# Part of K's projection moved from the prologue into the attention stage, with normalisation and transposes shared out anew

**Trace summary.** How to read it: one execution, slowest core, us unless ns; L and a number is a source line. 1 busy time by engine, 2 the same in 40 slices (tenths; PEclk the granted TensorE clock), 3 DMA queues, 4 the chain that set the end, 5 groups by cost and what they waited for, 6 DMA issues and landing times.

```text
span 650.2 us, 21607 instructions; the slowest of 8 cores (640.8 to 650.2 us)
## 1 busy us (share of the span) xinstructions
PE 589.0 (91%) x8264; PEld 357.5 (55%) x8264; DVE 336.5 (52%) x667; ACT 571.9 (88%) x678; POOL 174.4 (27%) x214
## 2 busy tenths in 40 slices
PE   1899996999999999999998999999999997988874
PEld 1799984556566566555454555545455443444443
DVE  3798741452332332346678767767666545553110
ACT  2587654799999999999999999999999997999995
POOL 2464412220000000002153443635333342241110
PEclk9999999799999999999999999999999998999998
DMA  8989607741110211144596779779766565612220
GB/s 237 284 246 267 205 11 92 190 110 26 45 38 20 51 26 26 45 114 91 138 218 148 185 164 210 194 154 201 172 151 179 149 169 125 139 35 65 78 71 17
DMA packets 110948, 82.70 MB, mean 127 GB/s; under 512 B 38016, under 2 KB 100480, under 8 KB 110848
## 3 DMA queue, kind: packets, MB, share of 16 engines
q1 hardware_dynamic: 108352, 77.61, 46.7%
q0 software_dynamic: 2352, 3.67, 3.7%
q10 hardware_dynamic: 144, 0.03, 0.0%
HBM read 55.61 MB, written 14.68 MB: 108 GB/s over the span
## 4 chain that ended last, share of the span: by engine, by line
PE 68%; ACT 9%; issue 7%; DVE 7%; DMA 5%; POOL 2%; SPq 1%; DVEq 0%; ACTq 0%; POOLq 0%
PE sT L1019 18%; PE O L1052 17%; PE sT L943 8%; ACT eT L900 8%; PE pm L910 7%; PE pm L914 7%; PE pm L992 7%; DMA qS<-qring 2%; DMA w8s<-wk 2%; DVE amx L789 1%; PE O L929 1%; DMA xqT<-xqb 1%; DVE on L857 1%; POOL x L749 1%; PE pm L929 1%
## 5 line engine op out<-in xcount | busy, mean ns | idle before, releaser
L900 ACT ACTIVATE eT<-sT 128x1024 bf16<-128x1024 f32 (+1 forms) x576 | 499.6, 996 | 25.9 <-PE sT L1019 22.9
L1052 PEld LDWEIGHTS O<-v_aug,eT 128*128 128x128 bf16 x4224 | 146.0, 98 | 92.6 <-issue 91.2
L1052 PE MATMUL O<-v_aug,eT 128*128 128x65 bf16 x4224 | 179.3, 195 | 5.8 <-DVE Wv L845 2.8
L1019 PE MATMUL sT<-xnT,kT 64*128 64x512 bf16 (+3 forms) x672 | 109.4, 371 | 15.3 <-ACT eT L900 14.8
L749 POOL TENSOR_SCALAR x<-x,rstd,nmr 128x1024 f32<-128x1024 f32 x32 | 48.3, 1510 | 182.6 <-DMA x<-x 182.6
L1019 PE MATMUL sT<-qS,kT 64*128 64x512 bf16 (+1 forms) x240 | 71.6, 360 | 7.4 <-DMA qS<-qring 5.1
L992 PE MATMUL pm<-w8s,xqT 128*128 128x512 bf16 x256 | 70.9, 382 | 4.6 <-DVE v_aug L807 3.4
L1019 PEld LDWEIGHTS sT<-xnT,kT 64*128 64x128 bf16 x672 | 29.0, 93 | 79.2 <-issue 73.3
L1019 PE MATMUL sT<-qring,kT 64*128 64x512 bf16 x240 | 71.9, 361 | 0.7 <-ACT eT L900 0.7
L840 DVE RECIPROCAL linv<-O 128x4 f32<-128x4 f32 x64 | 11.6, 182 | 114.9 <-PE O L1052 114.6
L910 PE MATMUL pm<-Wv,xnT 128*128 128x128 bf16 x960 | 66.2, 219 | 2.5 <-DVE qring L803 1.4
(11 more groups left out here) (60 smaller groups left out, 489.9 us busy)
## 6 DMA issues: line engine op xcount, KB each, us to landing
x<-x SPq DMA_DIRECT2D x42, 512.0 KB, 5.0
out<-on SPq DMA_DIRECT2D x46, 256.0 KB, 3.3
xst<-x SPq DMA_DIRECT2D x22, 512.0 KB, 6.4
xres<-xr SPq DMA_DIRECT2D x32, 256.0 KB, 4.7
on<-out SPq DMA_DIRECT2D x21, 256.0 KB, 5.0
qS<-qring SPq DMA_DIRECT2D x40, 64.0 KB, 2.4
out<-Wv SPq DMA_DIRECT2D x10, 256.0 KB, 3.6
xnT<-xnT SPq DMA_DIRECT2D x24, 64.0 KB, 3.1
```

Source lines behind the costliest of these rows:

```text
L900: a.activation(eT[u % NE][:, span], sT[u % 3][:, span], AF.Exp).then_inc(s_exp, 1)
L1019: ins = t.matmul(sT[u % 3][:, at:at + 512 - q0], kT[64 * up:64 * up + 64, h, 2 * s + unit, :], rhs[64 * up:64 * up + 64, q0:512], start=Tr ...
L1052: ins = t.matmul(O[:, 65 * it:65 * it + 65], eT[(2 * n + blk // 2) % NE][:, o:o + 128], v_aug[:, 4 * s + blk, h, :], start=(s == 0 and blk ...
```

**Timings so far.**

| What | Value |
|---|---|
| measured time, median of 3 | 653.42 us (652.34 to 654.75) |
| span of the profiled execution (slowest core; cores 640.8 to 650.2) | 650.2 us |
| busy: TensorE / ScalarE / VectorE / POOL | 589.0 / 571.9 / 336.5 / 174.4 us |
| prologue, 20 to 40 us: TensorE, ScalarE, POOL busy of 20 us; DMA | 18.47, 14.88, 10.40; 255 GB/s |
| prologue, 90 to 100 us: TensorE busy of 10 us; DMA | 10.00; 15 GB/s |
| last wait of a `kT` scatter, then first exchange of queries issued | 100.58 us, 101.75 us |
| idle of ScalarE for scores between 97 and 125 us | 8.6 us in 4 waits, longest 5.6 us |
| POOL `rstd` / `nmr` / `vpe`, mean of one | 570 / 267 / 237 ns |
| 150 to 290 us: exponentials; TensorE's value and query products | 137.0 us (163); 34.1 us (480), 24.4 us (89) |

**Computes.**

```python
xn = _layernorm(x, axis=-1)
qkv = jnp.einsum('bsd,de->bse', xn, qkv_weights)        # 16 heads of 64
q = transpose(pre_q, (0, 2, 1, 3)).reshape(-1, S, Dh)
v = transpose(pre_v, (0, 2, 1, 3)).reshape(-1, S, Dh)
k = transpose(pre_k, (0, 2, 3, 1)).reshape(-1, S, Dh)   # reshaped, not transposed back
a = softmax(causal(q @ k.T / sqrt(Dh)))
s = (a @ v) merged over heads
x_scale = max(amax(|xn|), 1e-6) / 127
g = silu((round(xn / x_scale) @ weight_q.T) * x_scale * weight_scale + bias)
x = x + s * g
```

**Modification.**

- K's channels are split: channel groups 0 to 9 of 16 (5/8) stay in the prologue, `kk` now 160 columns wide; groups 10 to 15 (3/8) become 16 groups `("k", g)` of two row tiles each, products of 96 columns through `pm`, due from step 40 on, 3.4 steps apart. The first step that reads a key block above the split waits for all of them. VectorE scatters them. `wk` is stored in the new order in two inputs; `w8` is loaded when the last of them is done, and the int8 layer waits too.
- Normalising: POOL takes tiles 1, 2, 3 of 4, ScalarE tile 0; the bf16 tiles have 4 buffers, x has 7. POOL's small operations handle two tiles at a time from tile 4 on.
- Copying transposes: ScalarE takes tiles 0, 1, 3 of 4, VectorE tile 2.
- The two early queries come before the two early v groups, and their exchange is issued in the prologue. The wait that held the later weights back until then is gone. Preparing the int8 layer's first inputs moves from step 0 to step 76.

```diff
-NX = 6
+NX = 7
+NXB = 4
...
+SPLIT = 10
+WA, WB = 16 * SPLIT, 16 * (16 - SPLIT)
+LATE_K = (40, 3.4)
+POOL_NORM = (1, 2, 3)
+ACT_COPY = (0, 1, 3)
...
-EARLY = {9: ("v", 0, 0), 10: ("v", 1, 0), 12: ("q", 1, 0), 13: ("q", 2, 0)}
+EARLY = {9: ("q", 1, 0), 10: ("q", 2, 0), 12: ("v", 0, 0), 13: ("v", 1, 0)}
...
-AT = {2: [("wv", 0)], 3: [("wq", 0)], 6: [("wv", 1)], 8: [("wq", 1)]}
-REST = [("hold",), ("cst",), ("wv", 2), ("wq", 2), ("w8",), ("wv", 3), ("wq", 3)]
+AT = {2: [("wq", 0)], 4: [("wv", 0)], 6: [("wkb",)], 8: [("wq", 1)], 10: [("wv", 1)]}
+REST = [("cst",), ("wv", 2), ("wq", 2), ("wv", 3), ("wq", 3)]
...
+PREPARE = 76
...
-                if last[0] == "q":
-                    add(("swap",) + last[1:])
+            swap = last
...
+            if 2 * j + 8 < NT:
+                add(("small", 2 * j + 8, 2))
+            ahead("load", 2 * j + 13)
+            if swap and swap[0] == "q":
+                add(("swap",) + swap[1:])
...
+        for g in range(self.NT // 2):
+            groups.append((LATE_K[0] + LATE_K[1] * g, 0, ("k", g)))
...
+            if 2 * s + 2 > SPLIT:
+                for g in range(self.NT // 2):
+                    finish(("k", g))
...
-            elif e[0] == "hold":
-                g.wait_ge(s_swap[0], 32)
...
+            elif e[0] == "norm" and normer(e[1]) == "pool":
+                i = e[1]
+                if i >= NXB:
+                    g.wait_ge(s_tr, i - NXB + 1)
+                g.wait_ge(s_nmr, i + 1)
+                g.tensor_scalar(xnb[i % NXB][:], xst[i % NX][:], rstd[:, i:i + 1], nmr[:, i:i + 1],
+                                ALU.mult, ALU.add).then_inc(s_xn["pool"], 1)
...
+            elif e[0] == "k" and e[2] == 7:
+                g, b = e[1], plan.bank(*e[:2])
+                v.wait_ge(s_bank, b + 1)
+                v.tensor_copy(kd[:, :, 2 * SPLIT:32, 4 * g:4 * g + 4], pm[:, 0:4 * WB].rearrange(
+                    "p (m h n) -> p h n m", m=4, h=NH)).then_inc(s_free, 1)
...
+            elif e[0] == "tr" and copier(e[1]) == "act":
+                i = e[1]
+                c, j = i // 4, i % 4
+                a.wait_ge(s_tr, i + 1)
+                a.activation(xnT[:, c, :, 128 * j:128 * j + 128],
+                             trb[i % 2][:].bitcast(BF16).rearrange("p (k f) -> p k f", k=8),
+                             AF.Copy).then_inc(s_xT["act"], 1)
...
-                a.activation(kd[:, :, 2 * i:2 * i + 2], sT[i % 2][:, 0:512].rearrange(
-                    "p (m n) -> p n m", m=2), AF.Copy).then_inc(s_sca, 1)
+                a.activation(kd[:, :, 0:2 * SPLIT, 2 * i:2 * i + 2], sT[i % 2][:, 0:2 * WA].rearrange(
+                    "p (m h n) -> p h n m", m=2, h=NH), AF.Copy).then_inc(s_sca, 1)
...
-                                sT[i % 2][64 * h:64 * h + 64, 256 * m:256 * m + 256],
+                                sT[i % 2][64 * h:64 * h + 64, WA * m:WA * m + WA],
                                 xnT[:, c, k, 128 * j + 64 * m:128 * j + 64 * m + 64],
-                                Wk[:, k, 256 * h:256 * h + 256], start=(k == 0), stop=(k == 7))
+                                WkA[:, k, h, :, :], start=(k == 0), stop=(k == 7))
...
+            elif e[0] == "k":
+                g, part = e[1:]
...
+                i, m = 2 * g + part // 4, part // 2 % 2
+                col = 128 * (i % 4) + 64 * m
+                at = WB * (part // 2)
+                for k in range(4 * (part % 2), 4 * (part % 2) + 4):
+                    for h in (0, 1):
+                        ins = t.matmul(pm[64 * h:64 * h + 64, at:at + WB], xnT[:, i // 4, k, col:col + 64],
+                                       WkB[:, k, h, :, :], start=(k == 0), stop=(k == 7))
...
+                if 2 * s + 2 > SPLIT and not late:
+                    late.append(n)
+                    t.wait_ge(s_free, 1 + max(plan.bank("k", k) for k in range(NT // 2)))
```

More of the change, by code:

```diff
@@ L32 @@
 CALM = 150
-DUE = {1: 110, 2: 130, 5: 150, 3: 170, 6: 190, 4: 210, 7: 230, 0: 250}
+DUE = {1: 116, 2: 134, 5: 153, 3: 172, 6: 191, 4: 211, 7: 230, 0: 250}
+SPLIT = 10
[3 more added lines that the diff above has]
+ACT_COPY = (0, 1, 3)
 PREP = (7.0, 3.0, 2.8, 2.6, 1.5)
@@ L77, in __init__ @@
             kind = e[0]
-            if kind in ("q", "f", "v") and e[-1] < 7:
+            if kind in ("q", "f", "v", "k") and e[-1] < 7:
                 continue
-            key = e[:-1] if kind in ("q", "f", "v") else e
-            for name in (kind,) + (("bank",) if kind in ("q", "f", "v") else ()):
+            key = e[:-1] if kind in ("q", "f", "v", "k") else e
+            for name in (kind,) + (("bank",) if kind in ("q", "f", "v", "k") else ()):
                 self.place[name, key] = count.get(name, 0)
@@ L92, in first_part @@
         NT, add = self.NT, self.seq.append
[L93 to L99, removed]
+        for e in (("load", 0), ("load", 1), ("wk",), ("load", 2), ("load", 3), ("load", 4), ("load", 5), ("load", 6),
+                  ("stats", 0), ("small", 0, 1), ("norm", 0), ("stats", 1), ("small", 1, 1), ("norm", 1),
+                  ("cast", 0), ("tr", 0), ("tr", 1), ("cast", 1), ("load", 7), ("load", 8),
+                  ("stats", 2), ("small", 2, 1), ("norm", 2), ("stats", 3), ("small", 3, 1), ("norm", 3),
+                  ("kk", 0), ("kk", 1), ("scat", 0), ("scat", 1), ("tr", 2), ("tr", 3),
+                  ("stats", 4), ("stats", 5), ("small", 4, 2), ("kk", 2), ("norm", 4), ("norm", 5), ("scat", 2),
+                  ("load", 9), ("load", 10), ("stats", 6), ("stats", 7), ("small", 6, 2),
+                  ("load", 11), ("load", 12)):
             add(e)
@@ L123, in first_part @@
             ahead("stats", 2 * j + 8)
-            ahead("load", 2 * j + 12)
+            if 2 * j + 8 < NT:
[3 more added lines that the diff above has]
+                add(("swap",) + swap[1:])
         if last:
@@ L228, in free @@
                 c = g[1] // 4
+                if st.get("kdone", 0) < self.NT // 2:
+                    return False
                 if any(e[0] == "th" for _, e in later) or tiles[st["fdone"]] != g[1]:
@@ L271, in advance @@
             seq.append(g + (k,))
-            st["pe"] += 0.2165
+            st["pe"] += 0.17 if g[0] == "k" else 0.2165
             st["k"] += 1
@@ L279, in advance @@
                     timed.append((st["pe"] + 2.2, ("swap",) + g[1:]))
+                elif g[0] == "k":
+                    st["kdone"] = st.get("kdone", 0) + 1
+                    if st["kdone"] == self.NT // 2:
+                        timed.append((st["pe"] + 1.0, ("w8",)))
                 elif g[0] == "f":
@@ L425, in pace @@
             return min(most, 8.0)
-        prepare(0.0)
-        prepare(1.0)
         credit = 0.0
@@ L451, in second_part @@
             move(n)
+            if n == PREPARE:
+                prepare(st["pe"])
+                prepare(st["pe"] + 1.0)
             emit(st["pe"])
@@ L490, in build_program @@
     wq_h = nc.dram_tensor("wq", [NH // 2, 128, D], F32, kind="ExternalInput").ap()
-    wk_h = nc.dram_tensor("wk", [D, DL], F32, kind="ExternalInput").ap()
+    wk_h = nc.dram_tensor("wk", [128, 16 * WA], F32, kind="ExternalInput").ap()
+    wkb_h = nc.dram_tensor("wkb", [128, 16 * WB], F32, kind="ExternalInput").ap()
     wv_h = nc.dram_tensor("wv", [NH // 2, 128, D], F32, kind="ExternalInput").ap()
@@ L513, in build_program @@
     xnT = sb("xnT", [128, NC, 8, TC], BF16)
-    Wq = sb("Wq", [128, NH // 2, 8, 128], BF16)
-    Wv = sb("Wv", [128, NH // 2, 8, 128], BF16)
+    Wqv = sb("Wqv", [128, 2, NH // 2, 8, 128], BF16)
+    Wq, Wv = Wqv[:, 0], Wqv[:, 1]
     w8s = sb("w8s", [128, 8, DL], BF16)
@@ L523, in build_program @@
     bnst = sb("bnst", [128, 2, 12], F32)
-    vpe = sb("vpe", [128, 2], F32)
+    vpe = sb("vpe", [128, 4], F32)
     rstd = sb("rstd", [128, NT], F32)
@@ L542, in build_program @@
     first = ExitStack()
-    Wk = sb("Wk", [128, 8, DL], BF16, first)
     xst = [sb(f"xst{i}", [128, D], F32, first) for i in range(NX - 2)] + x2
-    xnb = [sb(f"xnb{i}", [128, D], BF16, first) for i in range(2)]
+    xnb = [sb(f"xnb{i}", [128, D], BF16, first) for i in range(NXB)]
     first.close()
-    wkst = [w.bitcast(F32).rearrange("p (k f) -> p k f", f=DL)
-            for w in (Wq[:].rearrange("p q k f -> p (q k f)"), w8s[:].rearrange("p k f -> p (k f)"))]
+    wkst = Wqv[:].rearrange("p w q k f -> p (w q k f)").bitcast(F32)
+    wk = w8s[:].rearrange("p k f -> p (k f)")
+    WkA = wk[:, 0:16 * WA].rearrange("p (k a h n) -> p k a h n", k=8, a=2, h=NH)
+    WkB = wk[:, 16 * WA:16 * DL // 2].rearrange("p (k a h n) -> p k a h n", k=8, a=2, h=NH)
     eT = [sb(f"eT{i}", [128, 1024], BF16) for i in range(NE)]
@@ L566, in build_program @@
     gB = [xnT[:, GATES[c][0], GATES[c][1]:GATES[c][1] + 4, :] for c in range(NC)]
+    kd = kT[:].rearrange("p h t (e m) -> p h (t e) m", m=G)
     sT = [ps(f"sT{i}", [128, 1024], F32) for i in range(3)]
@@ L577, in build_program @@
     s_wkc = [sem("dve_wk"), sem("pool_wk")]
+    s_wkb = sem("wk_late_in")
```

(104 more changed lines are left out.)

**Predicted.** TensorE was taken to bound the part up to the first softmax step, ScalarE the steady stage. 653.4 - 16 (prologue) - 7 (exchange) + 4 (late products) = 634 us, 8 times in 10 between 626 and 644.

**After the run.** The edit cost 4.6% of the run time.

The changed kernel takes 684.78 us (median) against 653.42 us: the ratio is 1.046, 95% interval 1.042 to 1.050. It is slower by some 31 us, where 19 us less were forecast.

A forecast was written before the change was run, and what follows sets the result against it.

The forecast's parts named there:

- TensorE's slack: Steps 40 to 95: most of some 26 us of late K products should fit there, at 4 us charged.
- pipelined latency: Steady stage, 150 to 200 us: TensorE's 49.35 busy us of 50 was said to count pipelined latencies.
- the bound: Steady stage: it belongs to ScalarE, whose 576 exponentials take 499.6 us, 48.8 of 50 us busy between 150 and 200.
- my 16: Prologue: the first softmax step was to come 16 us earlier, at about 86 us instead of 102.
- the two limits that I named: Prologue: POOL's normalising (up to 1.51 us a tile) and x's arrival (238 GB/s) hold a tile near 1.9 us.
- 7 us from issuing the exchange: After the first softmax step: about 7 of the 12.4 us that the exchange of queries holds the chain go.
- the other side: Steps 40 to 95 and prologue: TensorE full, 26 us and more land, prologue near old length; about 660 us; slower 0.03.
- The other half of that rival: Steps 40 to 95: narrow products are bound by their weight loads, so all 26 us and more land; slower 0.03.

**Why the prediction was wrong.**

**The main cause: TensorE had almost no room where the products were put.** The 3/8 of K's products that the change moved into the attention steps (late K below) I sized at 26 us and took for work that mostly fits into TensorE's slack; I charged 4 us, and waved away TensorE's 49.35 busy us of 50 as pipelined latency. The products themselves were sized well: in the trace of the kernel after, 64 of them, 32 pairs, hold the chain of waits for 1.55 us, 48 ns a pair and 25 us in all.

```profile
197.82 1.55 PE pm L1058 x64
```

But 25.1 us of other products, spread over the same steps with all of K in the prologue and not one instruction in another order, lengthened these steps by 23.8 us, 95% of their time. Late K lengthened them by 19.4 us (148.0 to 167.4). Putting all of K back into the prologue, with the rest of the change left in, took the kernel from 684.8 to 658.2 us, and these steps back to 147.3. The products' time isn't all there is to it: with the order kept and three quarters of the late products left out, steps 10 to 95 still took 158.2 us, 10.9 more than with all of K in the prologue, where the products that were left make 6.1 us at 48 ns a pair (an estimate). So the new order and the waits of its extra groups have some cost of their own there; how they share the 20 us with the products' time is open.

The evidence stood in the trace of the kernel before. Its steps 10 to 95 on the profiled core (TensorE, weight loads, VectorE, ScalarE, POOL; clock, DMA share, GB/s), and the lines that share out the chain of waits between 145 and 280 us:

```profile
128.20:276.40 148.20, 144.93 (x2171) 88.75 (x2169) 50.34 (x134) 143.28 (x171) 4.75 (x4) 1.00 0.18 45
...
by line: PE sT L1019 30.0%; PE O L1052 29.2%; PE pm L910 19.3%; PE pm L914 15.0%; ACT eT L900 4.6%; issue 1.8%; ACTq L899 0.1%
```

TensorE's four lines hold 93.5% of the chain, ScalarE 4.6%. ScalarE was 97% busy as well, and I read that as the bound; TensorE led, and ScalarE was close behind it. The same stretch with a part of K late, and then with the extra products and no late K:

```profile
116.00:284.00 168.00, 163.77 (x3129) 109.31 (x3137) 60.38 (x154) 145.26 (x170) 10.30 (x9) 1.00 0.22 52
```

```profile
124.70:295.70 171.00, 167.20 (x2500) 108.60 (x2513) 52.38 (x136) 145.87 (x170) 7.00 (x6) 1.00 0.20 46
```

ScalarE's work is 143 to 146 us each time; the length follows TensorE, with 3.3 to 4.2 us between its busy time and the stretch in all three. The Trainium skill, "Perfetto Trace Analysis", section "Identifying the Most-Contended Engine", would judge TensorE's headroom by MFU (the share of peak FLOP/s) and the busy share of its weight loads, and not by the busy share of its products. By the weight loads there was room (88.75 of 148.20 us, 60%); the run with extra products says there was next to none, and the measurement decides.

How ScalarE loses is seen in its waits: for scores it waited 22.0 us in 40 pieces in these steps after the change, the longest 1.3 us.

```profile
ACT eT L971 <- PE sT L1109: 22.0, 40, 1.3
```

**A second loss that I didn't see at all: steps 190 to 264, 19.8 us.** The forecast had no term for these steps. After the change neither engine is full there: TensorE and ScalarE are each busy for 138.27 of 163.4 us on the profiled core. With all of K in the prologue 14.7 us of it go; with the order kept and three quarters of the late products left out, it stays at 158.2 us against 161.4; with all late products in another order it is gone (144.6), but then steps 95 to 190 take 13.7 us more and the kernel still 685.9 us. So it belongs to one order of the instructions, which late K brought about. Three pieces of five steps each, from steps 195, 225 and 235 on, hold 15 of the 19.8 us (14.9, 12.9 and 18.1 us, where they took 9.6, 9.6 and 11.4). The largest stall, on the chain of waits between 568 and 575 us:

```profile
568.59 4.62 DMA xqT<-xqb
...
573.31 0.06 DVE xqb L859
...
573.91 0.19 DVE linv L905
...
574.19 0.06 DVE on L910
```

and the waits of the two engines there (start us, us, what, idle before it and who ended it):

```profile
573.31 0.69 DVE L859 TENSOR_SCALAR xqb<-x 128x1024 bf16<-128x1024 f32 x1 [6.44 <-DMA xqT<-xqb]
...
574.73 0.91 PEld L1142 LDWEIGHTS O<-v_aug,eT 128*128 128x128 bf16 x16 [6.03 <-issue]
574.76 1.04 PE L1142 MATMUL O<-v_aug,eT 128*128 128x65 bf16 x16 [5.57 <-DVE on L910]
```

VectorE stands in order behind an input of the int8 layer whose one buffer is still being transposed by DMA, and the normalisation of a head, for which TensorE waits, stands behind that. TensorE is idle for 5.6 us here, for 5.6 to 6.0 us at this place on each of the eight cores, and its clock falls (below). Why the total came out alike in two orders with the loss in different stages isn't settled: about 25 us of products cost 36 us after step 0 in the one (582.2 against 546.3 with all of K early) and 34 in the other, and what beyond the products' own time is stalls and what is clock I can't share out.

**The prologue gained 7.1 us, not 16.** I expected a pair of 160 columns to take 77 ns, and it does (1.23 us for 16). I then let a tile take 1.9 us instead of 2.3, by POOL's normalising and by the arrival of x. That is 12.8 us over 32 tiles, so 3 of my 16 had no source from the start. Between the ends of K's products of tile 8 and of tile 27 (41.4 and 86.7 us) a tile took 2.4 us, before the change 2.6 (41.6 to 90.2). Both stretches hold two groups of early queries or values of some 1.9 us each; without these it is 2.2 and 2.4, so a tile gained 0.2 us and not 0.4. The first nine tiles gained 0.2 us in all. Neither of the two limits that I named set the pace alone: POOL normalised a tile in 1.19 us, not 1.51, and was busy for 14.01 of 20 us between 60 and 80 us; VectorE waited for x for only 2.5 us between 40 and 90 us, while SyncE's loads waited for a free buffer of x for 43.2 us between 20 and 90 us. No engine is full between 60 and 80 us: TensorE 17.43, POOL 14.01, VectorE 12.49 and ScalarE 11.37 of 20 us, DMA 0.87. The chain between 40 and 90 us, before and after:

```profile
by line: PE sT L943 72.8%; PE O L929 11.1%; PE pm L929 8.9%; PE sT L910 7.6%
```

```profile
by line: PE sT L1015 39.7%; issue 15.5%; PE O L1001 11.1%; PE pm L1001 7.8%; PE sT L985 6.7%; DVE bnst L834 5.1%; PE sT L981 3.8%; POOL xnb L803 3.3%; ACT xnb L936 2.5%; POOL rstd L792 1.4%; POOL nmr L796 0.9%; DVE mv L837 0.6%; ACT qring L
```

Before, it was TensorE alone; after, TensorE's lines hold 69%, 15.5% is issue (time without a wait that the profile shows), and the rest goes through every other engine in turn. Giving normalisation to POOL and copies to ScalarE brought no gain that shows: with the old sharing and narrow K products step 0 starts at 98.2 us, with the new sharing at 96.4, 97.9 and 98.6 us in three executions of the same prologue. So the gain of the prologue itself is known to about 2 us only. That the hand-over from engine to engine sets the pace is read from this chain and wasn't tested by itself. The clock fell in the gaps too: the cores stood at 1.2 GHz for 8.5 us of the prologue on average, before the change never.

**The exchange of queries gained 1.8 us, not 7.** I expected 7 us from issuing the exchange of the queries' halves during the prologue. It is gone from the chain, as forecast, but I sized it by one core. The 12.4 us on the chain, and 24.4 us for steps 0 to 10, were those of the slowest core; the median core took 19.8 us there, and 18.0 after the change. TensorE itself waited for the exchange 5.1 us on that core, 0.7 to 2.6 us on four others and not at all on three.

The sum of the stages (prologue, steps 0 to 10, 10 to 95, 95 to 190, 190 to 264): -7.1 - 1.8 + 19.4 + 2.4 + 19.8 = +32.7 us, beside 31.4 measured. I had named the other side, TensorE truly full and a prologue near its old length, and priced it at 660 us; by its own terms, 653.4 - 7 + 26, it is 672. It came at 685, since I charged only the products and no stalls of a new order. The other half of that rival, that narrow products are held up by their weight loads, didn't come: 48 ns a pair, where I had counted 50.

**What to carry to other kernels.**

When two engines both stand above 95% in a stretch, as here, either can be the bound: ask the chain of waits which of them leads before calling the other one's busy time "latency", and if in doubt add known work to it and see whether it shows. Moving work out of a prologue pays only if the later stage has real gaps on that engine; here 8 to 10 us were gained and 34 to 36 lost. Size a wait by several cores and not by the slowest alone, which can be slowest because of that wait (24.4 us against a median of 19.8 here), and expect a planned order of instructions to bring stalls of its own when work is added to it.

**What the runs showed of the hardware.**

In the stall above TensorE was idle from 569.2 to 574.8 us. Its granted clock fell to half, 1.2 GHz, at 572.3 us and stayed there for 6.8 us, so for the first 4.4 us of the work that had resumed:

```profile
566.00:569.00 3.00, 2.97 (x25) 1.04 (x24) 0.60 (x2) 3.00 (x4) 1.27 (x1) 1.00 0.47 107
569.00:575.00 6.00, 0.43 (x7) 0.27 (x6) 1.59 (x4) 2.04 (x3) 0.00 (x0) 0.78 0.89 252
575.00:580.00 5.00, 4.67 (x41) 2.01 (x40) 2.83 (x4) 0.99 (x2) 3.23 (x3) 0.58 0.30 79
```

So a stall is paid a second time, here with 2.2 us at most; the same 6.8 us at half clock follow this stall on all eight cores. The Trainium skill, "TensorE: Matmul & The Clock Gate", section "What's actually happening", says that the clock has two states and follows how busy TensorE has lately been; the trace agrees, 1.00 ahead of the stall and 0.58 behind it. In steps 190 to 264 the cores stood at 1.2 GHz for 19.2 us on average after the change and for 2.1 us before it, which can cost 9.6 us at most.
